# Score matmuls in 32x64 tiles over four PSUM banks, one slot order, one bank for key/query tiles

### Which function is being tuned?

```python
def gnn(x, Wqkv, bqkv, Wproj, bproj, adj):          # x: (128, 64, 512)
    q, k, v = split(x @ Wqkv + bqkv)                # 16 heads of 32
    mask = adj + eye(64) > 0
    scores = where(mask, einsum('bhnd,bhmd->bhnm', q, k) / sqrt(32), finfo.min)
    y = einsum('bhnm,bhmd->bhnd', softmax(scores), v)
    return merge(y) @ Wproj + bproj

x = layernorm(x + gnn(x, *layer0, adj))
x = layernorm(x + gnn(x, *layer1, adj))
```

### What was edited?

Scores become one matmul for each head and graph: 32 rows (one head) by 64 columns (all queries of a graph), with 64 keys streamed; the four heads of a 128-row tile go to four PSUM banks. Keys are kept once, with their bias, without zeros. To free two banks for that, key/query tiles have one bank outside the start, and the output projection shares its two banks with PV. All slots have one order: one key/query tile, V of the next slot, scores, PV, the second tile, projection. V, x loads and splits and the points where the next layer's weights are split move by one slot. The bias of keys and queries is laid out by partition on the host and loaded ahead of the Q weights.

```diff
-QKA = [[2], [4], [6], []]
-QKM = [[], [], [7], []]
-QKB = [[3], [5], [], [TILES, TILES + 1]]
+QKA = [[3], [5], [7], [TILES + 1]]
+QKB = [[4], [6], [TILES], [TILES + 2]]
...
-        k_x = [sb(f"k_x{b}", [P, KT, HL, TOK]) for b in range(2)]
-        half = sb("half", [P, HL])
-        b_kx = sb("b_kx", [P, LAYERS, HL, KT])
+        k_t = [sb(f"k_t{b}", [P, KT, TOK]) for b in range(2)]
...
-        ps_s = pb("ps_s", [P, H * NODES])
-        ps_qk = [pb(f"ps_qk{b}", [P, TOK]) for b in range(2)]
+        ps_s = pb("ps_s", [P, RT, E])
+        ps_qk = pb("ps_qk", [P, TOK])
         ps_v = pb("ps_v", [P, E])
-        ps_z = pb("ps_z", [P, E])
-        ps_y = pb("ps_y", [P, 2, E])
+        ps_zy = pb("ps_zy", [P, 2, E])
...
+            for layer in range(LAYERS):
+                sp.dma_start(b_qk[:, layer, :], weights[layer][4]).then_inc(bias_qk_in, LOADED)
             load_w(0, Q0)
-            with nc.allow_non_contiguous_dma(reason="biases by partition, once"):
-                for layer in range(LAYERS):
-                    b = weights[layer][1][0:2 * E].rearrange("(t p) -> p t", p=P)
-                    sp.dma_start(b_qk[:, layer, :], b).then_inc(bias_qk_in, LOADED)
...
+        def qk_bank(t, count):
+            return ps_zy[:, 1, :] if isinstance(count, int) and count <= TILES and t % 2 else ps_qk[:]
...
-                if isinstance(count, int) and count <= 2:
-                    pass
-                else:
+                if not isinstance(count, int) or count > TILES:
+                    pe.wait_ge(qk_kept, count - 1)
+                elif count > 2:
                     pe.wait_ge(qk_kept, count - 2)
...
             def scores(par, p):
-                w = HL * NODES
                 for g in range(KT):
                     for rt in range(RT):
-                        rows, c0 = slice(ROWS * rt, ROWS * rt + ROWS), rt * E + g * w
+                        rows = slice(DH * rt, DH * rt + DH)
                         for b in range(2):
                             m0 = p * P + b * NODES
-                            for nh in range(HALVES):
-                                r, n0 = Q * (HALVES * b + nh), m0 + nh * Q
-                                last = nc.tensor.matmul(
-                                    ps_s[r:r + Q, c0:c0 + w].rearrange("p (h m) -> p h m", h=HL),
-                                    q_t[par][rows, g, n0:n0 + Q], k_x[par][rows, g, :, m0:m0 + NODES],
-                                    start=True, stop=True)
+                            last = nc.tensor.matmul(ps_s[NODES * b:NODES * b + NODES, rt, g * NODES:(g + 1) * NODES],
+                                                    q_t[par][rows, g, m0:m0 + NODES], k_t[par][rows, g, m0:m0 + NODES],
+                                                    start=True, stop=True)
...
             def slot(s):
-                if s.k == 0:
-                    pe.wait_ge(wv_low, 2 * s.layer + 2)
-                if not v_ahead(s, 0):
-                    values(s, 0)
                 next_tiles(s, QKA[s.p])
-                next_tiles(s, QKM[s.p])
-                if not QKM[s.p]:
-                    next_scores(s)
+                if s.has(1):
+                    if s.k == UNROLL - 1:
+                        pe.wait_ge(wv_low, 2 * s.pair(1)[0] + 2)
+                    values(s, 1)
+                next_scores(s)
                 pe.wait_ge(v_kept, s.count(1) + V_CREDIT)
                 pe.wait_ge(shuffled, s.count(1, MOVES))
                 pe.wait_ge(yl_kept, s.count(0) + YL_CREDIT)
+                pe.wait_ge(z_ready, s.count(0) + Z_CREDIT)
...                                                  # PV, then:
-                if QKM[s.p]:
-                    next_scores(s)
                 next_tiles(s, QKB[s.p])
-                if s.has(1) and v_ahead(s, 1):
-                    values(s, 1)
...
-                    for hl in range(HL):
-                        last = nc.scalar.activation(k_x[par][:, t, hl, :], ps_qk[t % 2][:], ACT.Identity,
-                                                    scale=half[:, hl:hl + 1], bias=b_kx[:, layer, hl, t:t + 1])
+                kept = k_t[par][:, t, :] if t < KT else q_t[par][:, t - KT, :]
+                bias = b_qk[:, layer, (t + KT) % TILES:(t + KT) % TILES + 1]
+                last = nc.scalar.activation(kept, qk_bank(t, count), ACT.Identity, bias=bias)
...
             def slot(s):                             # VectorE
                 b = s.k % 2
-                if s.has(-1):
-                    add_residual(s, -1)
                 if s.has(1):
                     dve.wait_ge(exp_done, s.count(2))
                     sum_rows(1 - b)
-                keep_v(s, 0)
-                if s.has(1):
                     invert_sum(s.count(2, SOFTMAX_STEPS))
-                if s.has(AHEAD):
-                    keep_next_xl(s, 0)
                 if s.has(-1):
+                    add_residual(s, -1)
                     moments(s, -1)
+                if s.has(1):
+                    keep_v(s, 1)
+                if s.has(XA):
+                    keep_next_xl(s, XA)
```

More of the change, by code:

```diff
@@ L48 @@
 HALVES = NODES // Q
-RT = 2
-ROWS = P // RT
-HL = HG // RT
+RT = P // DH
 STAGES = 3
@@ L56 @@
 AHEAD = 2 * GROUP
-LOAD = AHEAD + 2
+XA = AHEAD + 1
+LOAD = AHEAD + 3
 X_RING = 4
@@ L146, in gnn_kernel @@
         stored = [sem(f"stored{b}") for b in range(2)]
-        half_set = sem("half_set")
-        kx_bias = sem("kx_bias")
         mask_step = sem("mask_step")
@@ L201, in place @@
         def place(g, hh):
-            return (hh // HL) * (H // RT) + g * HL + hh % HL
+            return hh * KT + g
         class Slot:
@@ L268, in run_slots, with y_of @@
                     between(layer + 1)
-        def y_of(ps):
-            return ps[:, :, 0:E // 2].rearrange("p b (g n) -> p b g n", g=KT)
+        def y_of():
+            return ps_zy[:, :, 0:E // 2].rearrange("p b (g n) -> p b g n", g=KT)
+        def qk_bank(t, count):
+            return ps_zy[:, 1, :] if isinstance(count, int) and count <= TILES and t % 2 else ps_qk[:]
         def by_graph(y):
             return y[:].rearrange("p (g b n) -> p b g n", g=KT, b=2)
-        def v_ahead(s, plus):
-            return not s.has(GROUP + plus)
         block = ctx.enter_context(nc.Block())
@@ L368, in slot @@
                     load_w(s.layer + 1, Q0)
-                if switch and s.k == GROUP - 1:
+                if switch and s.k == 2:
                     sp.wait_ge(wk_low, 2 * s.layer + 3)
@@ L373, in slot @@
                     load_w(s.layer + 1, V0)
-                if switch and s.k == GROUP + 2:
+                if switch and s.k == 5:
                     sp.wait_ge(wq_low, 2 * s.layer + 3)
@@ L378, in slot @@
                     load_w(s.layer + 1, P0)
+                if switch and s.k == UNROLL - 1:
+                    sp.wait_ge(wv_low, 2 * s.layer + 3)
+                    load_w(s.layer + 1, P1)
                 if s.has(-2) and s.pair(-2)[0] + 1 < LAYERS:
@@ L388, in slot @@
                     shuffle()
-                if switch and s.k == UNROLL - 1:
-                    sp.wait_ge(wv_low, 2 * s.layer + 3)
-                    load_w(s.layer + 1, P1)
                 if s.has(-1):
@@ L428, in qk_tile @@
                 c0 = E + t * P if t < KT else (t - KT) * P
-                if isinstance(count, int) and count <= 2:
-                    pass
-                else:
+                if not isinstance(count, int) or count > TILES:
+                    pe.wait_ge(qk_kept, count - 1)
+                elif count > 2:
                     pe.wait_ge(qk_kept, count - 2)
-                dense(ps_qk[t % 2][:],
+                dense(qk_bank(t, count),
                       lambda r: wqk_h[:, r, c0:c0 + P], lambda r: wqk_l[:, r, c0:c0 + P],
@@ L437, in scores, with values @@
             def scores(par, p):
-                w = HL * NODES
                 for g in range(KT):
                     for rt in range(RT):
-                        rows, c0 = slice(ROWS * rt, ROWS * rt + ROWS), rt * E + g * w
+                        rows = slice(DH * rt, DH * rt + DH)
                         for b in range(2):
                             m0 = p * P + b * NODES
-                            for nh in range(HALVES):
-                                r, n0 = Q * (HALVES * b + nh), m0 + nh * Q
-                                last = nc.tensor.matmul(
-                                    ps_s[r:r + Q, c0:c0 + w].rearrange("p (h m) -> p h m", h=HL),
-                                    q_t[par][rows, g, n0:n0 + Q], k_x[par][rows, g, :, m0:m0 + NODES],
-                                    start=True, stop=True)
-                last.then_inc(s_done, 1)
+                            last = nc.tensor.matmul(ps_s[NODES * b:NODES * b + NODES, rt, g * NODES:(g + 1) * NODES],
+                                                    q_t[par][rows, g, m0:m0 + NODES], k_t[par][rows, g, m0:m0 + NODES],
+                                                    start=True, stop=True)
```

(117 more changed lines are left out.)

### What does the profiler show before the change?

One profiled execution on the slowest core, in us unless ns is written; L12 is line 12 of the kernel. 1 busy time (PEld: TensorE's weight loads), 2 busy tenths in 40 slices (PEclk: granted clock), 3 DMA queues, 4 the chain that ended last, 5 costly groups with the idle time before them and its releaser, 6 DMA issues. The chain is left out here.

```text
span 1757.1 us, 54813 instructions
## 1 busy us (share of the span) xinstructions
PE 1707.0 (97%) x22528; PEld 1358.8 (77%) x22528; DVE 1271.0 (72%) x1748; ACT 577.6 (33%) x785; POOL 703.7 (40%) x784
## 2 busy tenths in 40 slices
PE   6899999999999999999999999999999999999996
PEld 5677777877778777778777777777787777777774
DVE  2777777877777777777876767777677777677765
ACT  5333333333333333233443333332333323333320
POOL 2243344344334334334653343343344334334334
PEclk9999999999999999999999999999999999999998
DMA  5234443443444443335453333333333333343333
GB/s 187 68 115 116 125 123 111 127 126 111 119 120 123 118 129 118 117 113 170 139 151 102 101 96 100 108 97 98 96 110 95 102 104 97 96 116 92 85 92 85
DMA packets 152945, 197.66 MB, mean 112 GB/s; under 512 B 29328, under 2 KB 70288, under 8 KB 152720
## 3 DMA queue, kind: packets, MB, share of 16 engines
q1 hardware_dynamic: 152720, 194.17, 38.2%
HBM read 76.62 MB, written 50.33 MB: 72 GB/s over the span
## 5 line engine op out<-in xcount | busy, mean ns | idle before, releaser
L792 POOL TENSOR_TENSOR e_s<-e_s,row_inv 128x1024 f32<-128x1024 f32 x128 | 282.2, 2205 | 943.3 <-DVE row_inv L663 943.3
L420 PE MATMUL ps_qk<-xt_h,wqk_l 128*128 128x512 f32 x1024 | 415.9, 406 | 14.6 <-DVE xt_l L672 9.4
L422 PE MATMUL ps_qk<-xt_h,wqk_h 128*128 128x512 f32 x1024 | 408.7, 399 | 0.0
L421 PE MATMUL ps_qk<-xt_l,wqk_h 128*128 128x512 f32 x1024 | 405.3, 396 | 0.0
L546 ACT ACTIVATE k_x<-ps_qk,b_kx,half 128x512 f32<-128x512 f32 x256 | 185.1, 774 | 223.1 <-PE ps_qk L422 220.6
L667 DVE STREAM_TRANSPOSE t_p<-e_s 128x512 f32<-128x512 f32 x256 | 167.0, 691 | 123.6 <-POOL e_s L792 119.5
L420 PEld LDWEIGHTS ps_qk<-xt_h,wqk_l 128*128 128x128 f32 x1024 | 193.5, 189 | 65.6 <-DVE xt_l L672 9.4
L558 ACT ACTIVATE e_s<-e_s 128x1024 f32<-128x1024 f32 x128 | 136.0, 1063 | 295.7 <-DVE e_s L654 295.7
L422 PEld LDWEIGHTS ps_qk<-xt_h,wqk_h 128*128 128x128 f32 x1024 | 193.6, 189 | 46.1
L421 PEld LDWEIGHTS ps_qk<-xt_l,wqk_h 128*128 128x128 f32 x1024 | 193.9, 189 | 44.4
L420 PE MATMUL ps_z<-wp_h,y_l 128*128 128x512 f32 x512 | 207.7, 406 | 10.1 <-DVE y_l L771 6.8
(11 more groups left out here) (43 smaller groups left out, 2088.5 us busy)
## 6 DMA issues: line engine op xcount, KB each, us to landing
p_t<-t_p SPq DMA_DIRECT2D x1024, 64.0 KB, 2.0
x_in<-x_t SPq DMA_DIRECT2D x64, 256.0 KB, 3.1
x_res<-x SPq DMA_DIRECT2D x64, 256.0 KB, 2.9
hidden<-z_out SPq DMA_DIRECT2D x64, 256.0 KB, 2.2
hidden_t<-z_t SPq DMA_DIRECT2D x64, 256.0 KB, 3.2
x_in<-hidden_t SPq DMA_DIRECT2D x256, 64.0 KB, 2.3
x_res<-hidden SPq DMA_DIRECT2D x64, 256.0 KB, 2.8
out<-z_out SPq DMA_DIRECT2D x64, 256.0 KB, 2.2
```

The source lines that it names most:

```text
L420: nc.tensor.matmul(ps, lhs_l(t), rhs_h(t), start=(t == 0), stop=False)
L421: nc.tensor.matmul(ps, lhs_h(t), rhs_l(t), start=False, stop=False)
L422: last = nc.tensor.matmul(ps, lhs_h(t), rhs_h(t), start=False, stop=(t == KT - 1))
L792: nc.gpsimd.tensor_tensor(e, e, row_inv[:].unsqueeze(2).to_broadcast([P, H, NODES]), ALU.mult).then_inc(normed, 1)
```

### How fast was the old version?

| | |
|---|---|
| time, median of 3 | 1759.8 us (1758.24 to 1759.96) |
| profiled execution | 1758.94 us, span 1757.1 us |
| TensorE (PE) busy | 1707.0 us, 97% |
| VectorE (DVE) | 1271.0 us, 72% |
| GpSimd (POOL) | 703.7 us, 40% |
| ScalarE (ACT) | 577.6 us, 33% |
| granted TensorE clock, mean | 0.99 |

### Faster or slower?

New time over old: 0.9831, so faster.

| | before | after |
|---|---|---|
| time, median of 4 | 1759.2 us | 1729.5 us (1727.2 to 1731.6) |
| ratio | | 0.9831, 95% interval 0.9814 to 0.9848 |
| profiled execution, its span | 1758.94, 1757.1 us | 1727.82, 1726.0 us |

The account below looks back on a forecast made before the run. TensorE, 97% busy, was taken to set the pace. Scores 13 us, third slots 15 us and about 3 us each from two start waits summed to 34 us saved: 1725 us predicted, between 1698 and 1752.

Parts of the forecast that it names:

- Its chances: For the whole kernel's time: 0.81 faster, 0.06 same and 0.13 slower.
- Scores with 64 streamed columns instead of 128: Score matmuls before PV: 0.78 us instead of 0.96, less 0.08 us for the switch; net 0.10 us for 128 slots, 13 us.
- the bias work: At the start, the 5.2 us wait for the zero-padded keys loses its bias work, about 3 us.
- The charge for the change of shape: Between scores and PV, which no longer share one tile shape: about 0.08 us added for the switch.
- One order for all slots: Every third slot of a group falls from 2.59 us to the others' 2.06: 0.5 us for some 31 slots, 15 us.
- Start and end, 6 us: Start: about 3 us from the key wait's bias work, about 3 from the first PV's 5.2 us wait, net of the end.
- No wait by the single key/query bank: Key/query tiles: V and both small blocks, or the projection, lie between two uses of the bank, so no wait expected.
- Slower if 64 weight columns bind (1850 us): Scores: if loading 64 weight columns instead of 32 binds, about twice 0.96 us, time near 1850 us; slower had chance 0.13.

### Why was the prediction right on the time and partly wrong on where it lay?

The change took 29.8 us off 1759.2 us; 34 us had been summed up. Main cause: TensorE, 97% busy before and 98% after, sets the pace, and the change shortened the stretch of small matmuls (the scores, and PV, the product of probabilities and V) between two dense blocks from 2.21 us (mean of the four slots of a group) to 2.01 us, in each of 128 slots. The pace fell by 0.17 us a slot, some 22 of the 29.8 us; the rest lies at the start, at the change of layer and at the end. That the sum came so near is in part luck: the slots were put at 28 us, start and end at 6, and they gave about 22 and 8. Its chances were less apt: if faster means by 2% at least, 1725 us stands at that edge, and the measured 1.7% falls under "same", which had 0.06.

With the old tiles and doubled keys put back alone, the kernel took 1748.6 us, so 19.1 us go with the scores; the other 10.7 us came without them, by the one slot order with its shared banks. These shares hold for the waits as the change placed them. With TensorE's waits for PV moved ahead of the scores, the old tiles took 1734.3 us and the new ones 1720.2 us: 25 of the 29.8 us could have been had with the old tiles, and the new ones are then worth 14.1 us, 8.1 of them at the start.

- **Scores with 64 streamed columns instead of 128.** The prediction put them at PV's 0.78 us instead of 0.96 and charged an estimate of 0.08 us for a change of tile shape: 0.10 us a slot, 13 us in all. The direction was right and the columns are the reason: streaming 128 columns through the new tiles took 24.8 us more. In the first two slots of a group, from which the 0.96 us came, the stretch fell by less than half of that, from 2.05 to 2.01 us; in the fourth it fell by more, from 2.16 to 2.01 us. Of the 19.1 us that were lost with the old scores put back, 7.2 us were there by the first PV (65.1 against 57.9 us), which leaves about 12 us for the slots. At the start the prediction had counted the bias work alone. The doubled copies count there too: with them TensorE waited twice for 1.5 us behind the first eight tiles, where it waits twice for 0.8 us with single copies.
- **The charge for the change of shape** came out near (scores to PV 0.90 us, predicted 0.86), but of two parts. New scores take 0.84 us, not 0.78; and 0.06 us more come from TensorE's waits that stand between scores and PV, though they are met long before. Moving those waits ahead of the scores took the changed kernel to 1720.2 us, 9.3 us less. What is left, 0.84 us, is what scores take with dense work behind them: no gain from PV starting under them shows. The Trainium skill, page "TensorEngine Tiling (Array Packing)", section "Key Properties", says that a change of tiling mode drains TensorE; the runs fit this, with 0.84 us in the new tiles either way, while the old tiles, in PV's own mode, let PV start at 0.90 us where they take 1.09 us ahead of dense work. No run shows the drain by itself.
- **One order for all slots.** The prediction said that every third slot of a group would fall from 2.59 us to the others' level, 15 us. Each did fall, to 2.01 us. The step that failed is that the other slots would keep theirs: with the old scores in the new order, scores to PV rose from 0.95 to 1.07 us in the first two slots of each group, and the mean stretch was 2.19 us against 2.21 before, so that by itself the order gained almost nothing there. (The time with the old scores is still 10.7 us below that of before; the pace accounts for 6 to 7 of them, 13.23 against 13.28 us a slot, and the rest was not taken apart.) One more wait (the residual of the slot before, needed since the projection shares PV's bank) had come between scores and PV. With all the waits moved ahead of the scores that kernel took 1734.3 us instead of 1748.6. Which of the four waits costs what was not tried. The new tiles lose only 0.06 us to them, and that is a part of their 19.1 us.
- **Start and end, 6 us.** The prediction took about 3 us from the wait of 5.2 us for the first key copies (their bias work) and about 3 from the first PV's wait of 5.2 us, net of what would come back at the end. Both waits are gone, 7.8 us were won by the 9th PV in the profiled executions, some 6 of them beyond the gain in pace, and nothing came back at the end. The bias work was a real part: with the old scores put back and the bias loaded early, a wait of 3.6 us stayed, behind the masked bias that VectorE forms. The early load by itself cannot be told from noise: with the bias loaded as before, the first PV came at 61.7 us instead of 57.9, but the time rose by 0.9 us, with overlapping ranges.
- **No wait by the single key/query bank:** right in the steady part. Two waits of 0.8 us at the start are all that it shows.
- **Slower if 64 weight columns bind (1850 us):** this did not come. Scores with 64 weight columns took less time than with 32 (0.84 against 1.09 us ahead of dense work), and with the streamed columns held at 128 they took 1.14 us, far from twice as long.
- **What the sum left out.** The stretch fell by 0.20 us, the pace by 0.17 us a slot (13.28 to 13.11). In the trace the twelve matmuls of the projection behind a key/query tile took 2.84 us, against 2.82 before and 2.78 with the old scores put back, so some 0.02 to 0.06 us a slot went there. Why they take longer was not tried.

### What carries over to other kernels?

Where one engine is busy all the time, count the stretch between its long blocks, slot by slot, rather than the busy time of the groups: the difference between slots shows what an order costs. A wait that is met long before is not free if it stands between two runs of small matmuls; put it ahead of the first run (9 us of 1729 here, 14 us where both runs have one tile shape). An order in which a result needs two other engines before the next dense block wants a dense block of another kind in between: without it in every third slot of a group of four the same kernel lost 56 us.

### What was not expected of the hardware?

- Waits on semaphores that are already met cost 0.17 us between two runs of 64 matmuls, as the trace lists them, in the same 64x32 tiles (1.07 against 0.90 us; 0.14 us net, since the second run then took 0.83 instead of 0.78 us) and 0.06 us between 32x64 and 64x32 tiles (0.90 against 0.84 us).
- Score matmuls with 64 weight columns and 64 streamed columns took 0.84 us for 64 of them; with 128 streamed columns 1.14 us, and in the old tiles with 32 weight columns and 128 streamed columns 1.09 us, each ahead of dense work. So the streamed columns count (0.30 us for 64 more), and at 128 streamed columns the change of tile, from 64x32 to 32x64, costs 0.05 us.
- Behind two runs of small matmuls and a wait of 1.6 us the granted clock fell from 1.00 to 0.50 in 11 of the first 30 third slots of a group: there some seven dense matmuls stepped by 0.43 us instead of 0.23. In the other 19, with the same order and waits of 1.6 to 2.0 us, the clock stayed at 1.00 and the dense matmuls kept to 0.23 us. In the changed kernel's steady slots the same small matmuls, with dense work right behind, left the clock at 1.00.
